# An attention and FFN kernel: first loads in another order, a semaphore for each weight matrix, and weight parts from batch 4 on

### What does this kernel compute?

```python
def xattn(q, k, v, ...):                       # q = layernorm(x), k = v = ctx
    ig = concat([q, k, v]) @ igate_kernel + igate_bias
    fg = concat([q, k, v]) @ fgate_kernel + fgate_bias
    cs = cumsum(log_sigmoid(fg), axis=2)
    log_D = where(ltr, cs - cs.T, -inf) + ig.T
    D = exp(log_D - max(log_D))
    C = (qh @ kh.T / sqrt(64)) * D
    h = (C / (maximum(abs(sum(C)), exp(-max_log_D)) + 1e-6)) @ vh
    return headwise_norm(h) * outnorm_scale

def lpbq_dequant(w):                           # blocks of 32 along a row, 4 bits
    wb = w.reshape(O, I // 32, 32)
    s = maximum(max(abs(wb), axis=-1) / 7, 1e-12)
    return (clip(round(wb / s), -8, 7) * s).reshape(O, I)

def ffn(x, w_gate, w_up, w_down):              # w_gate, w_up 768 x 256, w_down 256 x 768
    x = act_qdq(x)                             # 16 bits, one scale for the whole tensor
    up = act_qdq(x @ lpbq_dequant(w_up).T)
    gate = act_qdq(x @ lpbq_dequant(w_gate).T)
    gate = act_qdq(gate * fixed_qdq_u16(sigmoid(gate)))
    return act_qdq(gate * up) @ lpbq_dequant(w_down).T

x = x + xattn(layernorm(x), ctx, ctx, ...)
out = x + ffn(layernorm(x), w_gate, w_up, w_down)
```

### What does the change do?

- The two loads of the gate bias and of the norm scale move from the front of the queue to behind the three weight matrices; the load of the gate weights moves behind those of x (batches 0 and 1) and of the first context group, and has a semaphore of its own.
- Each weight matrix has its own semaphore. VectorE waits for w_gate before batch 4, and for w_up and w_down before batch 8.
- The weight parts run in batches 4 to 15 instead of 5 to 16. Four parts are exactly one matrix, and the empty batch 16 has no part.
- The two instructions that put the gate weights together run in step 1 of VectorE instead of ahead of all batches; TensorE waits for them ahead of the gates and no longer ahead of the first scores.

```diff
--- before.py
+++ after.py
@@ -54,7 +54,7 @@
 BLOCK = 32
 STRIPS = 3 * FF * HID // (P * HID)
 W_PARTS = BATCH - UNROLL
-W_LAG = UNROLL + 1
+W_LAG = UNROLL
 W_PART = STRIPS * HID // W_PARTS
 QMAX16 = 2.0 ** 15 - 1.0
 QMAX4 = 7.0
@@ -190,7 +190,8 @@
 
         passed = sem("passed")
         consts_loaded = sem("consts_loaded")
-        w_loaded = sem("w_loaded")
+        w_loaded = [sem(f"w_loaded{i}") for i in range(3)]
+        gate_w_loaded = sem("gate_w_loaded")
         consts_set = sem("consts_set")
         masks_zeroed = sem("masks_zeroed")
         w_step = sem("w_step")
@@ -378,9 +379,6 @@
 
         @block.sync
         def _(sp):
-            sp.dma_start(gate_w_raw[:, :, :].rearrange("p k g -> p (k g)"), gate_w).then_inc(consts_loaded, 16)
-            sp.dma_start(gate_bias[:, :], gate_b.partition_broadcast(P)).then_inc(consts_loaded, 16)
-            sp.dma_start(scale_row[:, :], norm_scale.partition_broadcast(P)).then_inc(consts_loaded, 16)
 
             def x_pair(b):
                 off = A_X + b * (HALVES * HID)
@@ -402,18 +400,21 @@
             def load_w(i):
                 if i < 2:
                     sp.dma_start(w_nat[:, i * FT * HID:(i + 1) * FT * HID].rearrange("p (s k) -> p s k", k=HID),
-                                 (w_gate, w_up)[i].rearrange("(s p) k -> p s k", p=P)).then_inc(w_loaded, 16)
+                                 (w_gate, w_up)[i].rearrange("(s p) k -> p s k", p=P)).then_inc(w_loaded[i], 16)
                 else:
                     sp.dma_start(w_nat[:, 2 * FT * HID:].rearrange("p (r k) -> p r k", k=FF),
-                                 w_down.rearrange("(r p) k -> p r k", p=P)).then_inc(w_loaded, 16)
+                                 w_down.rearrange("(r p) k -> p r k", p=P)).then_inc(w_loaded[i], 16)
 
             load_ctx(0)
+            sp.dma_start(gate_w_raw[:, :, :].rearrange("p k g -> p (k g)"), gate_w).then_inc(gate_w_loaded, 16)
             sp.dma_start(x_pair(PAIR), dram_pair(x, 1)).then_inc(x_loaded[1], 16)
             load_w(0)
             load_x(1)
             load_ctx(1)
             load_w(1)
             load_w(2)
+            sp.dma_start(gate_bias[:, :], gate_b.partition_broadcast(P)).then_inc(consts_loaded, 16)
+            sp.dma_start(scale_row[:, :], norm_scale.partition_broadcast(P)).then_inc(consts_loaded, 16)
             for g in range(2, BATCH // UNROLL):
                 load_x(g)
                 load_ctx(g)
@@ -522,6 +523,7 @@
                 pool.tensor_tensor(rstd[:, s, :, 0], rstd[:, s, :, 0], minus_half[:, 0:HALVES], ALU.pow).then_inc(rstd_ready, 1)
 
             over_batches(pool, lambda b, u: lagging(rstd1, 0, b, u))
+            pool.wait_ge(consts_loaded, 32)
 
             pool.wait_ge(gates_evac, GROUPS)
             pool.wait_ge(scores_ready, 2 * BATCH)
@@ -872,6 +874,7 @@
                 last.then_inc(q_trans, 1)
 
             def batch_gates(g):
+                pe.wait_ge(gw_ready, 1)
                 pe.wait_ge(ctx_loaded[g], 16)
                 pe.wait_ge(qt_ready, (g + 1) * UNROLL)
                 if g >= 2:
@@ -912,7 +915,6 @@
 
             transposes(0, 0)
             transposes(1, 1)
-            pe.wait_ge(gw_ready, 1)
             for n in range(BATCH):
                 if n == BATCH - 1:
                     batch_gates(GROUPS - 1)
@@ -1074,10 +1076,12 @@
             dve.wait_ge(gw_zero, 1)
             for h in range(NH):
                 dve.memset(gate_w_mat[(h % 2) * DH:(h % 2 + 1) * DH, h // 2, 2 * NH + h:2 * NH + h + 1], 1.0 / DH)
-            dve.wait_ge(consts_loaded, 48)
-            dve.tensor_copy(gate_w_mat[:, KT:2 * KT, 0:2 * NH], gate_w_raw[:, 0:KT, :])
-            dve.tensor_tensor(gate_w_mat[:, 0:KT, 0:2 * NH], gate_w_raw[:, KT:2 * KT, :], gate_w_raw[:, 2 * KT:3 * KT, :],
-                              ALU.add).then_inc(gw_ready, 1)
+
+            def gate_weights():
+                dve.wait_ge(gate_w_loaded, 16)
+                dve.tensor_copy(gate_w_mat[:, KT:2 * KT, 0:2 * NH], gate_w_raw[:, 0:KT, :])
+                dve.tensor_tensor(gate_w_mat[:, 0:KT, 0:2 * NH], gate_w_raw[:, KT:2 * KT, :], gate_w_raw[:, 2 * KT:3 * KT, :],
+                                  ALU.add).then_inc(gw_ready, 1)
 
             reg = [None]
 
@@ -1144,14 +1148,19 @@
 
             for b in range(W_LAG):
                 step1(b, b % UNROLL)
-            dve.wait_ge(w_loaded, 48)
+                if b == 1:
+                    gate_weights()
+            dve.wait_ge(w_loaded[0], 16)
             for b in range(W_LAG, 2 * UNROLL):
                 step_with_weights(b, b % UNROLL)
+            dve.wait_ge(w_loaded[1], 16)
+            dve.wait_ge(w_loaded[2], 16)
             with dve.Fori(2, BATCH // UNROLL) as it:
                 reg[0] = it
                 for u in range(UNROLL):
                     step_with_weights(it * UNROLL + u, u)
-            step_with_weights(BATCH, 0)
+            step1(BATCH, 0)
+            dve.wait_ge(consts_loaded, 32)
             dve.wait_ge(w_dq, W_PARTS)
             dve.tensor_reduce(red[:, 0:1], block_max, AX.X, ALU.max).then_inc(w_rowmax, 1)
             def split_weights(r):
```

### Where does the old version spend its time?

How to read it: one execution, slowest core, us unless ns; L and a number is a source line. 1 busy time by engine, 2 the same in 40 slices (tenths; PEclk the granted TensorE clock), 3 DMA queues, 4 the chain that set the end, 5 groups by cost and what they waited for, 6 DMA issues and landing times.

```text
span 506.8 us, 7277 instructions
## 1 busy us (share of the span) xinstructions
PE 356.4 (70%) x2108; PEld 250.2 (49%) x2108; DVE 390.1 (77%) x730; ACT 305.2 (60%) x432; POOL 228.1 (45%) x191
## 2 busy tenths in 40 slices
PE   0798875968878687438999999999600000499997
PEld 0576654967767676413444443333200000388886
DVE  3499849699999999963665549999997888846561
ACT  1466777456565656253554469999939998534220
POOL 2233303699899998710000007777775776000000
PEclk9989986555555555557999999999955555599999
DMA  7940043434545341110000002350141500224242
GB/s 264 403 195 1 2 90 123 126 106 133 137 124 151 99 124 41 42 42 0 0 0 0 0 1 124 155 217 1 59 190 48 200 1 0 83 84 167 99 149 83
DMA packets 27654, 48.98 MB, mean 97 GB/s; under 512 B 17968, under 2 KB 19696, under 8 KB 26096
## 3 DMA queue, kind: packets, MB, share of 16 engines
q1 hardware_dynamic: 27632, 48.73, 28.1%
HBM read 33.98 MB, written 14.75 MB: 96 GB/s over the span
## 4 chain that ended last, share of the span: by engine, by line
DVE 32%; PE 30%; ACT 14%; issue 11%; POOL 6%; DMA 4%; DVEq 1%; SPq 1%; ACTq 0%; POOLq 0%
PE psum L1010 14%; PE psum L1043 13%; POOL head_gain L565 5%; ACT arena L798 4%; ACT arena L824 4%; DVE umax L1405 4%; DVE gsmax L1430 3%; DVE arena L1247 3%; DMA arena<-w_down 2%; DVE floor_n L1236 2%; DVE wg_area L1435 2%; DVE sumsq L1252 2%; DMA arena<-x 2%; DVE xmax L1301 2%; ACT arena L803 1%
## 5 line engine op out<-in xcount | busy, mean ns | idle before, releaser
L611 POOL TENSOR_TENSOR arena<-arena,wg_area 128x1024 int32 x24 | 56.8, 2365 | 100.5 <-DVE wg_area L1435 100.5
L974 PE MATMUL psum<-arena 128*128 128x66 f32 x256 | 68.9, 424 | 24.9 <-POOL arena L538 19.1
L974 PEld LDWEIGHTS psum<-arena 128*128 128x128 f32 x256 | 61.7, 330 | 30.2 <-issue 26.7
L1010 PE MATMUL psum<-arena,wu_parts 128*128 (+1 forms) x288 | 65.9, 380 | 4.3 <-ACT arena L795 3.5
L1043 PE MATMUL psum<-wd_parts,arena 128*128 128x256 f16 x576 | 64.6, 276 | 4.4 <-DVE arena L1548 4.4
L1010 PE MATMUL psum<-arena,wg_area 128*128 (+1 forms) x288 | 64.3, 387 | 3.3 <-DVE arena L1390 3.3
L1043 PEld LDWEIGHTS psum<-wd_parts,arena 128*128 128x128 f16 x576 | 57.1, 99 | 11.9 <-issue 4.7
L861 PE MATMUL psum<-ident,red 128*128 128x128 f32 x6 | 2.5, 410 | 70.5 <-DVE red L1368 54.0
L1398 DVE TENSOR_REDUCE gmax<-arena (+1 forms) x24 | 29.3, 1220 | 27.7 <-ACT arena L782 27.7
L1010 PEld LDWEIGHTS psum<-arena,wu_parts 128*128 128x128 f16 x288 | 27.0, 98 | 42.6 <-ACT arena L795 9.2
L1010 PEld LDWEIGHTS psum<-arena,wg_area 128*128 128x128 f16 x288 | 28.6, 100 | 38.8 <-issue 6.3
(11 more groups left out here) (149 smaller groups left out, 823.2 us busy)
## 6 DMA issues: line engine op xcount, KB each, us to landing
arena<-running_max SPq DMA_DIRECT2D x16, 512.0 KB, 3.8
up_spill<-arena SPq DMA_DIRECT2D x4, 1536.0 KB, 5.1
arena<-up_spill SPq DMA_DIRECT2D x4, 1536.0 KB, 6.6
arena<-x SPq DMA_DIRECT2D x8, 512.0 KB, 6.3
arena<-ctx_t SPq DMA_DIRECT2D x4, 1024.0 KB, 7.5
arena<-ctx_nat SPq DMA_DIRECT2D x16, 256.0 KB, 5.0
x_spill<-arena SPq DMA_DIRECT2D x8, 512.0 KB, 2.7
arena<-x_spill SPq DMA_DIRECT2D x8, 512.0 KB, 4.3
```

Source lines behind the costliest of these rows:

```text
L611: pool.tensor_tensor(int_pair(c, j), int_pair(c, j), sigq[j], ALU.mult).then_inc(gs_ready, 1)
L974: last = pe.matmul(o, decay[s][:, place(h) * SEQ + half * P:place(h) * SEQ + (half + 1) * P], v_aug[v // PAIR][:, v % PAIR, 0, h, :], star ...
L1010: last = pe.matmul(bank[ft][:, :], parts[:, wp, k, ft * P:(ft + 1) * P], chunk_xq(c, xp, k), start=(n == 0 and k == 0), stop=(n == 2 and k ...
```

### How long did it take before?

| what | before |
|---|---|
| time, three runs | 508.26, 508.3, 509.27 us (median 508.3) |
| the profiled execution | 508.52 us, span 506.8 us |
| busy, share of the span | PE 70%, DVE 77%, ACT 60%, POOL 45% |
| w_gate | issued at 3.62 us, 9.9 us to landing |
| w_down | issued at 12.58 us, 10.2 us to landing |
| DVE's wait for the last gates, ahead of L1172 | 5.09 us, until 67.36 us |

### Did it help?

Faster: a run takes 1.6% less time than it did.

The changed kernel took 500.46 us (median of 4 runs, 499.68 to 500.93) against 508.78 us for the kernel before (median of 4 runs taken beside it, 508.26 to 510.17). The ratio is 0.9836, with a 95% interval of 0.9819 to 0.9853: 8.3 us faster. The forecast was 501.8 us, in a range of 499.6 to 504.2. The profiled execution took 499.68 us, its span is 497.9 us, 8.9 less than the 506.8 before. The page's busy totals hardly moved (TensorE 356.4 to 354.9 us, VectorE 390.1 to 389.5), so no work was saved; a wait was.

What follows compares the result with a forecast made beforehand. VectorE was taken to pace the first stage. The terms 9.4 - 3.3 + 0.4 = 6.5 us, with later stages just shifting, gave 508.3 - 6.5 = 501.8 us, between 499.6 and 504.2.

Steps and rivals of the forecast that it cites:

- The main cause: First stage, VectorE: weight parts start from batch 4 on w_gate alone, without the 6.34 us wait for w_down.
- The wait for w_up and w_down: First stage, batch 8: both matrices wanted only near 26.5 us and landed by 22.8, so no wait shows.
- the first term: First stage, VectorE: the twelve weight parts start at 13.4 us instead of 22.77, 9.4 us earlier.
- One more part ahead of batch 14's query: First stage, VectorE: an added part ahead of batch 14's normalisation gives back about 3.3 us.
- The last two groups of transposes: End of first stage, TensorE: about 2.2 us apart instead of 2.64, a gain of 0.4 us.
- The rival of a lower clock: First stage: TensorE at half clock, over 4 us a batch, costs 8 to 9 us, ending at 510; slower had 0.04.
- shifts of the clock in later stages: After the first stage: the clock's turns may move by a few us either way, setting most of the range.

### Why was the prediction right, and where it missed?

- **The main cause, as forecast.** The quantization of the FFN weights is cut into twelve parts, which VectorE does one per batch, and these steps pace the first stage. VectorE stood idle for 6.34 us ahead of the first part, until w_down landed at 22.77 us, while w_gate, the only matrix that this part needs, had long been there. With a wait for each matrix and the first part at batch 4 the parts start at 11.48 us without a wait. With this schedule alone, the loads left in the old order, the kernel took 503.69 us, 4.9 less than before. The changed kernel with one wait for all three matrices ahead of batch 4, everything else kept, took 508.71 us, ratio 0.9999 to the kernel before, against 500.46 with the separate waits.
- **The share of the order of the loads.** With the new order of the loads alone, one wait for all three matrices kept at its old place behind batch 4, the kernel took 506.18 us, 2.8 less than before. So a single wait does not lose all of the 8.3 us: it does when the parts are moved ahead to batch 4 as well, and at its old place it leaves the 2.8 us of the order.
- **The wait for w_up and w_down is hidden, as forecast.** VectorE shows no wait on w_up or w_down after the change, and its first stage runs on at 3.2 to 3.4 us a batch.
- **The step that failed: the size of the first term, 9.4 us.** I forecast that the first part starts when batch 4's statistics did, at 14.78 us, less the 1.4 us by which the x load is issued earlier once three small loads are gone from the front of the queue. It started 11.29 us earlier than before (22.77 to 11.48), 1.9 more. 1.55 of it is the order of the loads: with the three small loads put back to the front and the rest of the change kept, the first part started at 14.43 us, 2.95 later and not 1.4. Their transfers hold up what lies behind them in the queue: the statistics of batch 0 came 3.25 us earlier (7.45 to 4.20), and with the three loads put back they started at 7.55 again. The norm scale alone in front delayed them by 2.39 us and the gate bias alone by 1.29, of which 0.44 each are issue. The other 0.35 us (14.78 to 14.43) is that a part needs no x: it stands ahead of batch 4's statistics in its step, and these had waited 0.31 us for x.
- **The other terms were near.** One more part ahead of batch 14's query: forecast 3.3 us, measured 3.23 (the first part moved by 11.29 us, the transposes of batch 14 by 8.06, 58.88 to 50.82). The last two groups of transposes: forecast 0.4 us closer, measured 0.55 (2.64 to 2.09), of which 0.27 go again because ScalarE holds the next scores, which I had not foreseen. The sum with the measured terms is 11.29 - 3.23 + 0.55 - 0.27 = 8.34 us, and the gates are there 8.35 us earlier (67.36 to 59.01).
- **The rival of a lower clock did not come; the record shows the reverse.** I had named as the strongest way to a slower kernel that TensorE, without its rest before batch 5, is granted half its clock in the first stage. It was the kernel before that fell to 1.2 GHz there (granted clock 0.50 from 26 to 28 us), after TensorE had rested 3.56 us. The kernel with one wait ahead of batch 4 fell too (0.50 from 22 to 28 us, after a rest of 6.50 us), and the changed kernel, without the rest, stayed at 1.00. The fall cost the kernel before nothing that shows, for VectorE sets the pace: its parts kept their 3.23 us. The rival's price, 8 to 9 us, does not come out of the rows either. At the slow pace the scores of two batches start 3.90 us apart (11.11 to 15.01 in the changed kernel), not over 4; with the gates of four batches (1.93 and 0.44 us at full pace) taken at twice their time, my estimate is 5.1 us a batch and some 18 us over ten. In the attention stage the clock is 1.2 GHz (0.50) in both kernels.
- **What the total hid.** The forecast saving was 6.5 us and the measured one 8.3, short by 1.8, which is the missed 1.9 of the first term. The forecast time, 501.8 us, is only 1.3 above the measured 500.46, as the runs of the kernel before taken beside it had a median of 508.78 and not the 508.3 that I started from. I had set most of the range of 499.6 to 504.2 for shifts of the clock in later stages, and these were small: the gates come 8.35 us earlier, the last maximum ahead of the FFN 8.6, and the spans of the two profiled executions differ by 8.9. So the time fell inside the range partly by luck: room left for one thing took in the miss of another.

On the queue, the Trainium skill, page "DMA: Bandwidth & Descriptors", section "Queues, rings and completion order", says that within one DMA engine the descriptors of a queue are taken in ring order; by that rule whatever slows the first loads delays x, and the trace agrees: x came 2.39 us later behind one load of 128 KB, where the issue accounts for 0.44.

### What carries over to other kernels?

When several loads share one semaphore, look at which of them the first consumer needs; here the first part needed one of three matrices, and the shared wait made the pacing engine stand for 6.3 us. Work that is to hide a transfer must be cut so that each piece needs only one matrix, with enough pieces on the first matrix to last until the next has landed: here four parts were just one matrix. Moving the pieces ahead without splitting the wait costs time: 508.71 us against 506.18. And put small and broadcast loads behind the large ones that the first computation waits for, which was worth 2.8 us here; price them by what the timeline shows for the load behind them, not by the time of their issue.

### What did the runs show of the hardware?

- A broadcast load of 128 rows from one row of 1 KB delayed the next load's consumer by 2.39 us; a load of the same 128 KB from 128 different rows delayed it by 0.87. The issue is 0.44 in both. From 2 to 3 us the DMA engines were 62% busy at 95 GB/s with the broadcast and 56% busy at 175 GB/s with the plain load, and from 3 to 4 us 70% at 160 GB/s and 100% at 377 GB/s. That the reads of one address get into each other's way would fit, but no run here separates it from other reasons.
- The gate bias, 128 rows of 32 bytes and 4 KB in all, held up the next load by 0.85 us beyond its issue. The Trainium skill, page "DMA: Bandwidth & Descriptors", section "Specifications", puts the least size of a transfer at full rate at 512 bytes. The rows of 32 bytes agree with that (from 2 to 3 us the DMA engines were 70% busy at 39 GB/s); the rows of 1 KB from one address do not (the 95 GB/s above), and there the measurement decides.
- From 12 to 23 us the loads of the changed kernel moved 379 GB/s, and in the kernel before 396 GB/s from 14 to 23 us, both with the DMA engines busy nearly all the time (shares of 0.99 and 1.04). The Trainium skill, the same page, section "Where 436 GB/s comes from", puts the limit of the memory side at about 358 GB/s for one core, its half of a stack's 716. This program ran on one core, and these rows are above the 358; the measurement decides.
- TensorE's pace and the row of the granted clock: in the kernel before and in the changed one the first scores take 2.93 us where the row says 1.00. In the kernel with one wait for all matrices ahead of batch 4 the scores at 23.95 us take the same 2.93 us where the row says 0.50. So at the start the row shows 1.00 while the matmuls go at the pace of 0.50.
